# GpSimd multiplies each chunk's output by the gate; VectorE makes one product of it where it made two

**Profiler page.** How to read it: one execution, slowest core, us unless ns; L and a number is a source line. 1 busy time by engine, 2 the same in 40 slices (tenths; PEclk the granted TensorE clock), 3 DMA queues, 4 the chain that set the end, 5 groups by cost and what they waited for, 6 DMA issues and landing times. The chain is left out here.

```text
span 2697.9 us, 93822 instructions
## 1 busy us (share of the span) xinstructions
PE 2208.9 (82%) x36541; PEld 1554.5 (58%) x36542; DVE 1896.8 (70%) x3913; ACT 1300.8 (48%) x3667; POOL 1137.1 (42%) x1146
## 2 busy tenths in 40 slices
PE   3443269999999688889888888898888988889887
PEld 3333259999989345655555555565554655645545
DVE  4333523322322598999898988988889889999895
ACT  0000024444434365665665656656565566655663
POOL 3434624444444334436244363362533624436243
PEclk9999979999999899999999999999999999999998
DMA  4322532222222010010010100101001010010000
GB/s 141 120 92 99 194 124 72 73 71 72 73 68 72 21 33 21 25 43 22 24 31 15 43 22 24 36 15 39 22 24 42 14 34 22 25 43 22 24 22 22
DMA packets 105643, 135.04 MB, mean 50 GB/s; under 512 B 39360, under 2 KB 78816, under 8 KB 105056
## 3 DMA queue, kind: packets, MB, share of 16 engines
q0 software_dynamic: 23552, 61.38, 7.3%
q1 hardware_dynamic: 62448, 40.55, 5.7%
q10 hardware_dynamic: 19312, 28.33, 3.0%
HBM read 76.18 MB, written 54.00 MB: 48 GB/s over the span
## 5 line engine op out<-in xcount | busy, mean ns | idle before, releaser
L1461 DVE SCALAR_TENSOR_TENSOR att_cv<-att_psA,att_cw,att_cv 128x508 f32<-128x508 f32 (+2 forms) x660 | 479.3, 738 | 7.6
L999 PE MATMUL att_psA<-att_xt,att_wqkv 128*128 128x512 f32 x880 | 436.7, 629 | 16.9 <-DMA att_xt<-xn_cols 12.5
L1795 POOL TENSOR_TENSOR att_Sd<-att_S,att_mst 128x1024 f32<-128x1024 f32 x128 | 242.8, 1902 | 462.5 <-DVE att_S L1575 439.1
L734 PE MATMUL moe_psHT<-moe_xT,moe_w1s 128*128 128x128 f32 x2176 | 269.5, 278 | 0.0
L999 PEld LDWEIGHTS att_psA<-att_xt,att_wqkv 128*128 128x128 f32 x880 | 158.9, 196 | 188.0 <-issue 166.0
L744 PE MATMUL moe_psY<-moe_w,moe_hT 128*128 x1088 | 258.6, 381 | 0.0
L734 PEld LDWEIGHTS moe_psHT<-moe_xT,moe_w1s 128*128 128x128 f32 x2176 | 257.8, 194 | 0.2
L675 ACT ACTIVATE moe_hT<-moe_psHT,moe_b1T 128x128 f32<-128x128 f32 x544 | 155.1, 368 | 203.1 <-PE moe_psHT L734 203.1
L701 DVE TENSOR_TENSOR moe_y<-moe_psY,moe_b2b 128x256 f32<-128x256 f32 x136 | 57.8, 425 | 273.4 <-PE moe_psY L744 163.1
L1461 DVE SCALAR_TENSOR_TENSOR att_cv<-att_psC,att_cw,att_cv 128x508 f32<-128x508 f32 (+2 forms) x300 | 214.6, 736 | 0.6
L744 PEld LDWEIGHTS moe_psY<-moe_w,moe_hT 128*128 128x128 f32 x1088 | 197.6, 192 | 21.5
(11 more groups left out here) (247 smaller groups left out, 4415.2 us busy)
## 6 DMA issues: line engine op xcount, KB each, us to landing
expert_out<-moe_y POOLq DMA_DIRECT2D x136, 128.0 KB
route_x_in<-in_L_attn_x_dram SPq DMA_DIRECT2D x64, 128.0 KB, 3.8
xn_rows<-route_xn ACTq DMA_DIRECT2D x16, 512.0 KB, 3.8
xn_cols<-route_xnT ACTq DMA_DIRECT2D x16, 512.0 KB, 3.1
moe_w<-in_L_ffn_W_dram ACTq DMA_DIRECT2D x2, 4096.0 KB, 29.7
att_xt<-xn_cols SPq DMA_DIRECT2D x16, 512.0 KB, 4.4
att_xr<-in_L_attn_x_dram SPq DMA_DIRECT2D x64, 128.0 KB, 2.8
out_dram<-att_xr SPq DMA_DIRECT2D x256, 32.0 KB
```

The source lines that it names most:

```text
L734: last = nc.tensor.matmul(psHT[par][:, c * P:(c + 1) * P], w1s[:, par, d, c * P:(c + 1) * P], xT[:, par, d], start=(d == 0), stop=(d == DC ...
L999: last = MM(pair_bank(m, j)[:, h, :], wqkv[:, c, (2 * j + h) * P:(2 * j + h + 1) * P], xt[:, c, :], start=(c == 0), stop=(c == DC - 1))
L1461: last = V.scalar_tensor_tensor(out=late, in0=by_lane(pair_bank(m, j)[:, h, :])[:, :, 0:LT - d], scalar=cw[:, 2 * j + h, TAPS - 1 - d:TAPS ...
L1795: G.tensor_tensor(new, old, bc(mst[:, par, c, 4:4 + LANES, hs], 3, DV), op=ALU.mult).then_inc(s["sd_done" if two else "sd_half"], 1)
```

**Timings so far.**

| what | before |
|---|---|
| time, median of 3 runs | 2702.92 us |
| profiled execution: time / span | 2699.64 / 2697.9 us |
| PE (TensorE matmul) busy | 2208.9 us, 82% |
| DVE (VectorE) busy | 1896.8 us, 70% |
| ACT (ScalarE) busy | 1300.8 us, 48% |
| POOL (GpSimd) busy | 1137.1 us, 42% |
| mean granted TensorE clock | 0.972 of full speed |

**Reference program.**

```python
o = gated_delta_rule(q, k, v, g, beta)                 # scan over time, S is the state
gv = (x @ Wg).reshape(Bx, Tx, H, DV)
o = o * lax.rsqrt(jnp.mean(o * o, axis=-1, keepdims=True) + EPS) * norm_w
o = o * jax.nn.silu(gv)
return o.reshape(Bx, Tx, H * DV) @ Wo
```

**Modification.**

`gated` is new on GpSimd: it multiplies `O` by the gate in place, behind `squares` and ahead of `decay_sums` (third chunk of a group) and of `read(m, par, c + 1, 1)`, the second half of the decayed state. `scale_out` on VectorE waits for it and makes one product, `O` times `fo`, straight into `O3`.

```diff
             def scale_out(m, c):
                 n = GROUP * m + c
                 wait(dve, "f_done", n + 1)
-                V.tensor_tensor(heads(O[:, :]), heads(O[:, :]), bc(fo[:, :], 2, DV), op=ALU.mult).then_inc(s["o2_done"], 1)
-                wait(dve, "o2_done", n + 1)
-                wait(dve, "gate_done", n + 1)
+                wait(dve, "og_done", n + 1)
                 wait(dve, "otr_ready", n)
-                V.tensor_tensor(O3[:, :], O[:, :], gate[:, c, :], op=ALU.mult).then_inc(s["o3_done"], 1)
+                V.tensor_tensor(heads(O3[:, :]), heads(O[:, :]), bc(fo[:, :], 2, DV), op=ALU.mult).then_inc(s["o3_done"], 1)
...
+            def gated(m, c):
+                n = GROUP * m + c
+                wait(G, "osq_done", n + 1)
+                wait(G, "gate_done", n + 1)
+                G.tensor_tensor(O[:, :], O[:, :], gate[:, c, :], op=ALU.mult).then_inc(s["og_done"], 1)
...
             def factor(m, c):
...
-                wait(G, "o2_done", n)
+                wait(G, "o3_done", n)
                 G.tensor_tensor(fo[:, :], f1[:, :], mhalf[:, :], op=ALU.pow).then_inc(s["f_done"], 1)
...
                     squares(m, c)
+                    gated(m, c)
                     if more and c == 2:
                         decay_sums(f, 1 - par, 1)
                     if c < 3:
                         read(m, par, c + 1, 1)
                     factor(m, c)
```

More of the change, by code:

```diff
@@ L803, in attention @@
             "vector": "tap taps_done norm_read nq_done nk_done kk_used qk_used elim "
-                      "ks_scaled r_done o_sum s_half s_done ss_done o2_done o3_done acc1_done acc2_done fin_done",
+                      "ks_scaled r_done o_sum s_half s_done ss_done o3_done acc1_done acc2_done fin_done",
             "gpsimd": "wt_done sidx_done k_halo_step k_halo vq_halo_step vq_halo qg_ready knorm_done "
-                      "sd_half sd_done osq_done f_step f_done",
+                      "sd_half sd_done osq_done og_done f_step f_done",
         }
```

**Predicted.** VectorE's ties to the chain of the state, not its sum of work, set the pace; 44 us removed mostly becomes waiting, leaving 1 to 3 us of gain: 2701.5 us, within 2694 to 2709.

**Outcome.** The edit hardly moved the run time (+0.2%).

| what | before | after |
|---|---|---|
| time, median of 42 runs each | 2701.12 us (2685.29 to 2710.33) | 2705.13 us (2697.36 to 2721.94) |
| ratio, 95% interval | 1 | 1.002 (1.0011 to 1.003) |
| profiled execution: time / span | 2699.64 / 2697.9 us | 2706.96 / 2705.2 us |
| DVE busy | 1896.8 us | 1877.7 us |
| POOL busy | 1137.1 us | 1215.0 us |

The kernel became slower by 4.0 us in the medians, and by 3 to 8 us by the interval of the ratio: by little, but clear of 1. VectorE lost 64 instructions of 0.69 us, 44 us, yet its busy time fell by only 19 us. Something on VectorE must have grown longer by about 25 us.

The account below looks back on a forecast made before the run.

Parts of the forecast that it names:

- The removed product is worth nothing: VectorE's 0.69 us product, 44 us over 64 chunks: its saving turns into waiting for TensorE's update, ScalarE's t2 and keys' products.
- The 1 to 3 us that were to be left: What remains of VectorE's saving after the waits: 0.1 us here and there and 0.69 us in the tail.
- GpSimd's product costs about as much as the squares: The added product by the gate on GpSimd was put at about 1.04 us, as long as the squares.
- everything behind comes about 0.7 us later: Third chunk, GpSimd: decay_sums leaves 0.37 us idle, so the factor comes at 1796.4, not 1795.68; the removed product pays for it.
- The strongest way to slower: GpSimd's product or semaphore costs more; late factor pushes fourth chunk's taps, keys' product and inversion 0.35 us in 15 groups: 2708 us.
- The tail: End of the kernel, where the product removed from VectorE was to save 0.69 us.

**Why the prediction was right and where it failed.**

The forecast was 2701.5 us, 1 to 3 us faster than before. Measured were 2705.13 us against 2701.12: 4.0 us slower.

**The main cause.** The kernel is slower because an instruction of VectorE on the chain of the state now meets one of GpSimd. VectorE's residual R subtracts two tiles in SBUF. GpSimd makes the second half of the decayed state, which reads SBUF for 1.90 us; it used to be over when R started in a group's fourth chunk, and with the new product ahead of it it is not. R waits for its end and takes 1.48 us where it took 0.74. TensorE's solve needs R, and 0.2 us of the delay are hidden behind what TensorE did meanwhile; the stretch from the third chunk's second state addition to the fourth's first grows by 0.54 us, from 7.48 to 8.02, in 15 groups: 8 us. With R reading one of its operands from PSUM, and GpSimd's work left as the change has it, R took 0.69 us and the stretch was back at 7.48. With GpSimd's product added alone, and VectorE's two kept, R took 1.56 us and the stretch 8.52 (there VectorE's second product, 0.69 us, comes on top of the late factor). With the decayed half put back in its place, by moving another GpSimd instruction (decay_sums) behind it, R took 0.74 and the stretch 7.69. This shows the cause of the longer stretch. That the stretch makes the 4 us of the whole kernel is argued from it: the ratio was 0.9998 (0.9981 to 1.0016) with R from PSUM and 1.002 (1.0011 to 1.003) without, and these intervals overlap.

The Trainium skill has this rule, in "SBUF — State Buffer", section "Who interferes with whom": "A DVE instruction with two SBUF inputs contends with a GpSimd instruction that reads SBUF". By that page (section "SBUF: two separate sides") whoever starts first keeps the shared interface for its whole instruction. The traces agree: R ran to 0.55 us past the end of the GpSimd instruction that it met, whether 0.24, 0.94 or 1.55 us of that one were left when R started, and GpSimd's addition of 8 columns, which started behind R, ended 0.06 us behind it and took 0.65 us and not 0.20.

**The removed product is worth nothing: right.** The prediction held that VectorE's saving turns into waiting for TensorE's update, ScalarE's t2 and the keys' products. With that product left out and nothing added, the time was 0.9997 (0.9978 to 1.0016) of before, and VectorE's waits for TensorE's update and for its products of the keys grew by 41.0 us for 42.5 us of work less. The 1 to 3 us that were to be left are too little for this run to tell. VectorE, busy for eight to nine tenths of the attention, was not what set the pace.

**GpSimd's product costs about as much as the squares: mis-sized.** It was put at 1.04 us and took 1.27. The squares read one tile twice, the product two tiles. This makes the shift in the third chunk about 0.9 us and not 0.7: the decayed half started 2.20 us behind the state addition and not 1.29.

**In the third chunk "everything behind comes about 0.7 us later", and only the factor counts, so that the state addition starts as before: this step failed.** The prediction followed the shift to the factor `fo` and to VectorE's product that waits for it, and found it paid for by the product that VectorE no longer makes. That sum was nearly right: VectorE waited 0.17 us for the factor, and with R reading from PSUM the state addition came as before although the factor was late. But "everything behind" began with the decayed half itself, and that was followed only to its reader, which has time, not to what else runs on VectorE while it executes. That R starts just as the half ends was there to be read in the trace before (1793.45 and 1793.48); the shift alone, even at the smaller size, pushed the half into R. The collision was put at nothing, and it cost 0.54 us in each of 15 groups. That the time still fell within the range of 2694 to 2709 us was luck of a wide range: the forecast had the sign wrong.

**The strongest way to slower** was named as a late factor that holds what follows in the fourth chunk by 0.35 us, 2708 us in all. The size and the place were near, and one of its conditions held (GpSimd's product cost more), but the mechanism was not this: with the late factor kept and the collision taken away, the stretch was 7.48 us as before.

**The sum.** The fourth chunk's stretch grew by 0.57 us in the mean of 15 groups (7.63 to 8.20), 8.5 us. The rest of a group gave back 0.19 us in the mean (groups, from R to R, took 110.14 and 110.52 us in all); why is not shown, and it is little beside the 25 us by which runs of the kernel before differ (2685.29 to 2710.33). From the start of the first group to that of the last it is 5.8 us, the last group adds 1.5 us, and the two profiled spans differ by 7.3 us; the medians of 42 runs differ by 4.0.

**The tail** was expected to gain 0.69 us. In the last group no work on the next group's keys lies between a chunk's two state additions (2.70 us apart in the second and the third chunk, 4.3 in other groups), so GpSimd's queue is further behind, and R took 1.09, 2.09 and 2.10 us in the second, third and fourth chunk, where it took 0.74, 0.69 and 0.74. The stretches from a second addition to the next first one grew from 7.87 and 7.82 to 10.69 and 10.75 us ahead of the second and the third chunk. The fourth's stayed at 9.23 us: there TensorE makes an output product of 3.72 us (L1159) which ends behind even the late R. Of the 5.8 us by which the two stretches grew R's own growth is 1.8; the other 4.0 are TensorE's instructions, which ran at a lower granted clock there (in the second chunk's stretch the solve L1105 took 1.93 us for 1.10). With R reading from PSUM both were 7.82 us. Most of it came back behind the last addition (15.6 us from its start before, 11.7 after): 0.7 us by the removed product, as expected, and 3.2 us in TensorE's instructions, which ran there at a higher granted clock than before.

**What to carry to other kernels.**

A product moved to GpSimd has two prices: its own time in GpSimd's queue, and the new times at which everything behind it runs. For each GpSimd instruction that moves, look at which VectorE instructions with two operands in SBUF start while it runs, and whether one of those is on the chain; a saving on a busy engine is only worth something where no other wait ends at the same moment. Where such a collision costs, an operand in PSUM (if the value is there anyway) or another place in GpSimd's order takes it away, but the second may only move it to the next two-operand instruction. Such a wait shows as a longer instruction and not as idle time, so no list of waits names it: compare the durations of instructions that the change does not touch.

**What the runs showed of the hardware.**

- A VectorE instruction with two SBUF operands that meets one of GpSimd is not slowed in proportion: it ends about 0.55 us after the GpSimd instruction's end, in two different pairs (R with the decayed half, 1.48 us; the product by the factor with decay_sums, 1.49 us), and also in the last group, where R started earlier within the decayed half and took 2.09 us (to 2672.47, the half's end being 2671.92). In the changed kernel R met the half in all 16 second and all 16 fourth chunks, with 0.24 to 1.55 us of the half left, and ended 0.54 to 0.55 us behind its end each time. One operand from PSUM makes R immune in all 64 chunks: 687 ns median, 689 at most.
- A multiplication of 128x512 on GpSimd takes 1.04 us when both operands are one tile and 1.27 us with two full tiles, in place or into a tile of its own. With two tiles that are both spread over the operand by repeated elements (decay_sums) it takes 1.05 us, so it is not the number of tiles alone.
- In the last group TensorE has less to do, and its granted clock fell in different places. Before, it fell behind the last addition; after, in stretches in which TensorE waited longer for R (windows of us, PE busy, granted clock, DMA share, GB/s; before, then after):

```profile
2654.00:2658.00 4.00, 4.00 (x145) 1.00 0.01 4
...
2682.00:2690.00 8.00, 4.03 (x12) 0.65 0.06 16
2690.00:2698.00 8.00, 3.78 (x8) 0.71 0.06 16
```

```profile
2657.00:2664.00 7.00, 5.82 (x144) 0.52 0.01 2
2672.00:2678.00 6.00, 5.43 (x160) 0.72 0.03 7
...
2698.00:2705.00 7.00, 2.64 (x12) 0.98 0.14 38
```

The last output product of a chunk (L1159, 8 matmuls) took 3.78 us before, largely at the lower level of 1.2 GHz, and 1.99 us after, at 2.4 GHz. The other such product behind the last addition went from 2.91 to 1.97 us and the transposes from 1.11 to 0.66: together 3.2 us, which with VectorE's removed product make the 3.9 us by which this tail is shorter. So the last group's longer chunks (5.4 us) cost 1.5 us net. The clock can fall in these stretches without GpSimd's product: with VectorE's product left out and nothing added on GpSimd, it was 0.82 in the second chunk's stretch of the last group (9.38 us), where R took only 0.87 us. With R from PSUM, in both kernels, it was 1.00 in these stretches and 0.63 and 0.82 behind the last addition. Each is one profiled execution; what lowers the clock there was not tried.
